# Making the normed rows ahead of the experts on ScalarE instead of VectorE

### What is the reference?

```python
def _layernorm(x, axis=-1, eps=1e-05):
    m = jnp.mean(x, axis=axis, keepdims=True)
    v = jnp.var(x, axis=axis, keepdims=True)
    return (x - m) / jnp.sqrt(v + eps)
...
    def _L0_ffn_ref(x, Wr, br, W1, b1, W2, b2):
        probs = jax.nn.softmax(x @ Wr + br, axis=-1)
        ...
        gate = probs * keep                                  # top-p over the experts
        h = jax.nn.relu(jnp.einsum('bth,ehf->betf', x, W1) + b1[None, :, None, :])
        y = jnp.einsum('betf,efh->beth', h, W2) + b2[None, :, None, :]
        return jnp.einsum('bte,beth->bth', gate, y)
    x = L0_attn_out
    x = x + _L0_attn_ref(_layernorm(x, axis=-1), ...)
    x = x + _L0_ffn_ref(_layernorm(x, axis=-1), ...)
    return x
```

### What was edited?

Stage 4 of the preparation no longer makes the four tiles of normed rows on VectorE as (x - mean) * r. VectorE makes one small tile of offsets, -mean * r (128 x 4), and signals it; ScalarE waits for that signal and makes the four tiles as r * x + offset, at the same unit of its own list at which VectorE had them. TensorE's wait for the rows is the same semaphore as before. Ahead of the first slot, ScalarE has its stage 4 directly before its stage 5.

```diff
-        mr_ = {k: sb("m_" + k, [P, TILES]) for k in ("ve", "r", "q", "mx", "sum", "rs")}
+        mr_ = {k: sb("m_" + k, [P, TILES]) for k in ("ve", "r", "q", "nm", "mx", "sum", "rs")}
...
         m = {k: sem("moe_" + k) for k in
-             ("link", "xn", "xnT_ps", ...
+             ("link", "cols", "xn", "xnT_ps", ...
...
             def prep_at(u, n, h):                     # ScalarE
 
+                if u == 4:
+                    act.wait_ge(m["cols"], done(n, h))
+                    for i in range(TILES):
+                        last = act.activation(xn[h][:, i, :], xg(n, h)[:, i, :], ACT.Identity, scale=mr_["r"][:, i:i + 1],
+                                              bias=mr_["nm"][:, i:i + 1])
+                    last.then_inc(m["xn"], 1)
                 if u == 5:
                     act.wait_ge(m["xnT_ps"], done(n, h))
                     act.activation(xp[h][:, 0, :, :], tl(PREP), ACT.Copy, scale=X_SCALE).then_inc(m["xhi"], 1)
...
             high_1(2)
+            prep_at(4, 0, 0)
             prep_at(5, 0, 0)
...
                 if u == 4:                            # VectorE
                     prior()
-                    for i in range(TILES):
-                        last = dve.tensor_scalar(xn[h][:, i, :], xg(n, h)[:, i, :], mmv[:, i, 0:1], mr_["r"][:, i:i + 1],
-                                                 ALU.subtract, ALU.mult)
-                    last.then_inc(m["xn"], 1)
+                    dve.scalar_tensor_tensor(r["nm"], mmv[:, :, 0], -1.0, r["r"], ALU.mult, ALU.mult).then_inc(m["cols"], 1)
```

More of the change, by code:

```diff
@@ L207, in preln_layer @@
         m = {k: sem("moe_" + k) for k in
-             ("link", "xn", "xnT_ps", "xhi", "xlo", "lg_ps", "lg", "e", "gate", "gT_ps", "gT", "b2_ps", "acc0",
+             ("link", "cols", "xn", "xnT_ps", "xhi", "xlo", "lg_ps", "lg", "e", "gate", "gT_ps", "gT", "b2_ps", "acc0",
               "up_ps", "hf", "hhi", "hlo", "dn_ps", "acc", "stored")}
```

### Where does the old version spend its time?

One profiled execution on the slowest core, in us unless ns is written; L12 is line 12 of the kernel. 1 busy time (PEld: TensorE's weight loads), 2 busy tenths in 40 slices (PEclk: granted clock), 3 DMA queues, 4 the chain that ended last, 5 costly groups with the idle time before them and its releaser, 6 DMA issues.

```text
span 565.3 us, 13673 instructions
## 1 busy us (share of the span) xinstructions
PE 513.6 (91%) x5115; PEld 400.5 (71%) x5115; DVE 419.6 (74%) x1191; ACT 424.2 (75%) x787; POOL 205.9 (36%) x496
## 2 busy tenths in 40 slices
PE   6967978997999899998999799989999899989996
PEld 5857965785688567875788578866787578756775
DVE  5766577788786968777776878686877786778675
ACT  1575549877786689677976798668967797679894
POOL 6028320287048800882068503880088100000000
PEclk8798797999999999999999999999999999999999
DMA  7810000100020001000020002000100000000000
GB/s 220 240 47 1 11 0 1 43 2 1 10 63 1 2 12 43 20 3 10 6 57 1 10 3 63 1 3 10 43 20 2 11 1 20 2 1 2 20 1 20
DMA packets 25201, 14.53 MB, mean 26 GB/s; under 512 B 9608, under 2 KB 23216, under 8 KB 25136
## 3 DMA queue, kind: packets, MB, share of 16 engines
q1 hardware_dynamic: 24784, 13.52, 9.2%
q10 hardware_dynamic: 352, 0.15, 0.1%
HBM read 10.65 MB, written 3.02 MB: 24 GB/s over the span
## 4 chain that ended last, share of the span: by engine, by line
PE 72%; DVE 15%; ACT 7%; issue 4%; DMA 1%; DVEq 0%; ACTq 0%
PE bank L1433 23%; PE bank L1420 22%; DVE hp L1077 6%; PE bank L1300 3%; ACT hp L618 3%; ACT w1f L614 2%; PE bank L1320 2%; PE bank L1338 2%; PE bank L1410 2%; PE bank L1241 1%; PE bank L1214 1%; PE bank L1341 1%; PE bank L1259 1%; PE bank L1322 1%; PE bank L1330 1%
## 5 line engine op out<-in xcount | busy, mean ns | idle before, releaser
L1077 DVE TENSOR_TENSOR hp<-w1f,hp 128x512 f16<-128x512 f32 x256 | 179.0, 699 | 90.1 <-ACT hp L618 89.4
L1420 PEld LDWEIGHTS bank<-w2p,hp 128*128 128x128 f16 x3072 | 192.4, 98 | 71.3 <-issue 10.7
L614 ACT ACTIVATE w1f<-bank,b1s 128x512 f32<-128x512 f32 x256 | 177.6, 694 | 66.1 <-PE bank L1433 59.9
L1420 PE MATMUL bank<-w2p,hp 128*128 128x128 f16 x3072 | 213.5, 219 | 8.1 <-DVE x_all L1058 8.1
L1433 PE MATMUL bank<-xp,w1p 128*128 128x512 f16 x768 | 209.6, 382 | 5.2 <-ACT hp L618 5.1
L618 ACT ACTIVATE hp<-bank,b1s 128x512 f16<-128x512 f32 x256 | 177.0, 691 | 0.0
L1433 PEld LDWEIGHTS bank<-xp,w1p 128*128 128x128 f16 x768 | 67.8, 98 | 43.4 <-ACT hp L618 6.5
L437 POOL TENSOR_TENSOR Yb<-Yb,Yt 128x120 f32<-128x120 f32 (+14 forms) x210 | 85.0, 405 | 16.5
L1058 DVE SCALAR_TENSOR_TENSOR x_all<-bank,gates,x_all 128x128 f32<-128x128 f32 x256 | 87.5, 344 | 3.5 <-PE bank L1420 1.8
L435 POOL TENSOR_TENSOR Yt<-Zb,Yb 128x120 f32<-128x120 f32 (+14 forms) x210 | 83.1, 396 | 16.5
L409 POOL TENSOR_TENSOR x_all<-Qs,x_all 128x512 f32<-128x512 f32 x6 | 7.7, 1282 | 158.2 <-ACT Qs L516 158.2
(11 more groups left out here) (210 smaller groups left out, 574.5 us busy)
## 6 DMA issues: line engine op xcount, KB each, us to landing
Zb<-lt_blocks SPq DMA_DIRECT2D x7, 512.0 KB, 4.4
x_all<-in_L_attn_out_dram SPq DMA_DIRECT2D x4, 512.0 KB, 5.6
w1f<-in_L_ffn_W_dram SPq DMA_DIRECT2D x1, 2048.0 KB, 10.7
w2f<-in_L_ffn_W_dram SPq DMA_DIRECT2D x8, 256.0 KB, 6.9
out_dram<-x_all SPq DMA_DIRECT2D x8, 256.0 KB, 2.3
lt_blocks<-LT SPq DMA_DIRECT2D x28, 16.0 KB, 1.5
x_blocks<-Yb SPq DMA_DIRECT2D x7, 64.0 KB, 1.5
XTD<-x_blocks SPq DMA_DIRECT2D x28, 16.0 KB, 1.7
```

The lines of the kernel that those rows point to most:

```text
L614: act.activation(hf[u % 2], bank[UP[u % 2]][:, :], ACT.Relu, bias=b1s[:, e, c:c + 1], scale=H_SCALE).then_inc(m["hf"], 1)
L1077: dve.tensor_tensor(hp[e % 2][:, 1, c, :], hf[u % 2], hp[e % 2][:, 0, c, :], ALU.subtract).then_inc(m["hlo"], 1)
L1420: ins = pe.matmul(tl(DOWN[e % 2])[:, i, :], hp[e % 2][:, a, c, i * P:(i + 1) * P], w2p[:, w, e, c, :], start=(c == 0 and j == 0), stop=(c ...
```

### How long did it take before?

| what | value |
|---|---|
| median of 3 runs | 566.28 us (564.53 to 566.79) |
| profiled execution, its own time | 566.99 us |
| profiled execution, span | 565.3 us |
| TensorE (PE) busy | 513.6 us, 91% |
| ScalarE (ACT) busy | 424.2 us, 75% |
| VectorE (DVE) busy | 419.6 us, 74% |
| GpSimd (POOL) busy | 205.9 us, 36% |
| share of the chain that ended last | PE 72%, DVE 15%, ACT 7%, issue 4% |

### Faster or slower?

Run time went up by 1.8%.

The changed kernel takes 574.89 us (median; 572.97 to 578.82), the kernel before 564.66 us beside it: a ratio of 1.018, with a 95% interval of 1.0141 to 1.022, so about 10 us slower. The profiled execution took 574.11 us, with a span of 572.4 us. The spans of the two traces lie only 7.1 us apart, because they began differently: in the first 78 us the mean granted clock of TensorE was 0.91 here and 0.85 in the trace of before. From the first group's router product to the last group's it is 436.1 us here (77.09 to 513.20) and 426.8 us before (79.30 to 506.08), so 9.3 us fall between those two points.

What follows compares the result with a forecast made beforehand. TensorE was taken to bound the slots: 0.7 + 0.6 = 1.3 us per slot, seven times 9 us, plus about 0.7 us for the first group, gave 566.3 + 9.8 = 576 us; with a little hidden, 575.5 us, range 571.5 to 580.

Steps and rivals of the forecast that it cites:

- Where the change acts, and its sign: In seven slots TensorE waits for the normed rows (13.7 us in all), so later rows slow the kernel; chance 0.89.
- The first term: In each slot's preparation, offset instruction plus four ScalarE copies replace 1.12 us of VectorE work: rows 0.7 us later.
- The second term: In each slot, ScalarE runs unit 24 before the float16 copy, so its low part and TensorE come 0.6 us later still.
- The third term: The first group's preparation, ahead of the slots, adds about 0.7 us.
- The other side: VectorE, relieved eight times, runs ahead and TensorE's other waits shrink equally: about 565 us; chance within 0.5% 0.07.

### Why the total came out, and which of its steps did not

The main cause of the 10 us is that the normed rows reach TensorE later, on the path that bounds the kernel, and that the longer stand of TensorE is often followed by a stretch at 1.2 instead of 2.4 GHz. By the runs about 4 us are the lateness and about 6 us the clock: with TensorE given spare products during its wait, the rows as late as in the changed kernel, the time was 569.01 us, against 574.89 us for the changed kernel and 564.94 us for the kernel before, timed beside it.

- **Where the change acts, and its sign.** The prediction said that TensorE stands for the normed rows once per slot (the stretch in which one group of rows runs through the experts), so that whatever makes them later is lost. Right: TensorE's wait for them grew from 13.7 to 18.8 us over seven slots. With the rows delayed by 0.8 us through spare VectorE work, ScalarE's list untouched, the kernel took 576.11 us, about as long as the changed one (574.89 us).
- **The first term, 0.7 us a slot for slower rows.** Right: an offset instruction 0.2 us apart from the root and four copies in 1.65 us, in place of 1.12 us. The rows were 0.73 us later (2.10 instead of 1.37 us from the last step of the root to the transposes). The trace has 478 ns for one copy and 0.39 us from one to the next. The Trainium skill, "ScalarE: Activation LUTs", section "What ACT_TABLE_LOAD costs", gives an activation as 186 ns + 0.833 ns a column, 93 ns more for each per-partition operand, and an overlap of about 93 ns in a row; the estimate by that page, 479 ns and 386 ns, agrees with the trace.
- **The second term, 0.6 us a slot from ScalarE's order, 4.2 us in all: this step failed.** In a unit (one of the 32 steps of a slot) ScalarE makes two activations, and one unit's two now stand between the rows and the rows' float16 copy. The step held that they would push that copy back by 0.6 us, and with it the copy's low part, which VectorE makes and TensorE already waited for. The copy did start later, but by 0.3 us (0.99 instead of 0.69 us behind the transposes), because the activations follow each other 0.57 us apart, and the first begins before the last copy's end. And the low part did not wait for the copy: it started 3.06 us behind the copy's end. Over the whole trace after, VectorE waited for the copy once, 2.8 us, in the first group, ahead of the slots. In the slots the low part stands behind VectorE's work on the units, which follows ScalarE's hidden values, and there ScalarE caught up: TensorE paces the units at 1.32 us, ScalarE needs about 1.15 us for one in a row, and by the second unit it was level again. At full clock the low part started 4.63 us and the router's product 5.37 us behind the transposes, as before (4.63 and 5.38 us), with the same wait of 0.77 us. TensorE's waits for the low part fell in sum from 5.8 to 4.8 us: three of the four slots with the low clock had shorter ones (0.46 to 0.65 us), and in one slot the kernel before had waited 1.14 us. ScalarE's order can cost, but beyond that slack: with ScalarE's four copies made beside VectorE's rows, so that ScalarE was released 0.7 us behind the rows, the product did come 0.6 us later in each slot, and that kernel took 570.60 us. With only two of the four copies on ScalarE and the rows on time the kernel took 564.22 us, no different from before.
- **The third term, 0.7 us for the first group, ahead of the slots: not borne out.** The kernel with spare products in the slots has the changed kernel's start, and in its trace TensorE did not wait for the first group's rows: their transposes started at 76.49 us, 0.1 us later than before (76.40 us), with the same mean clock of 0.85 up to there. In the trace of the changed kernel TensorE did wait for them, 1.12 us, but that execution was granted 0.91 in its start, and its transposes came at 74.15 us; there is no trace of the kernel before with such a start to set beside it.
- **What the sum left out: the clock.** The prediction priced TensorE's work at full clock throughout. In the profile after, four of seven preparations have a mean granted clock of 0.86 over 12 us, where before all have 1.00; each cost 1.5 us more from the transposes to the router's product (6.90 instead of 5.37 us), 6 us together. That the stand is its cause was shown by giving TensorE seven spare products ahead of each wait: the rows were as late, all seven windows were granted 1.00, and the time was 569.01 us, 5.9 us less than the changed kernel's.

  The Trainium skill, "TensorE: Matmul & The Clock Gate", section "Part 1: The HAM clock gate", says that a monitor of how busy TensorE has been sets its clock, and lists 1.2 GHz for an idle and 2.4 GHz for a busy engine. By that rule a longer stand can cost more than its length, and here the trace agrees: behind four of the seven stands the mean granted clock was 0.86.
- **Why the total was near nevertheless.** The sum stood 9.8 us above the kernel before, and the forecast of 575.5 us a little lower; about 4 us of the sum were for ScalarE's order and 0.7 us for the first group. The first of these came to nothing, the second to about 0.1 us, and the clock, which had no term, cost about 6 us. The one error filled the other's place: the sign and the first term were right for the reason given, but that the total came so close was luck.
- **The other side.** It was held possible that VectorE, rid of about 1 us eight times, would run ahead and shorten TensorE's other waits on it, so that nothing would be lost. This did not happen. VectorE did get less work (412.7 instead of 419.6 us), but its wait for ScalarE's activations grew from 89.4 to 104.8 us: it stood at that place anyway, and TensorE's waits for VectorE's gathers stayed at 6.3 us in the slots (6.7 us before).

What stays open: which of the stands is followed by the low clock and which not. Four of seven were in the one trace of the changed kernel, and the runs of that kernel lie 6 us apart. Nor is it shown why TensorE's clock in the start differs from one execution to another, which moves the time as well.

### What carries over to other kernels?

Moving work between engines that are equally busy in the mean is priced by the one wait at which its result ends: here 0.7 us of lateness in each of seven slots. Where TensorE stands at that wait, look at the granted clock behind it in the trace, window by window: a stand that grows by less than a microsecond cost more through the clock than through its length, and spare products during the wait gave back the clock's part, half of the work on each engine all of it. A delay of another engine behind the wait counted here only for what exceeded the slack with which it keeps up with TensorE; before such a delay is added to a sum, it is worth looking in the trace for who waits for the delayed instruction.

### What did the hardware show that was not expected?

- TensorE's clock fell behind stands of 2.5 to 3.5 us in nine of seventeen cases: four of seven with the change, five of seven with the rows made late on VectorE, and in none of the first slots of three other kernels (2.62 us in the kernel before). Behind stands of 1.8 to 1.9 us it fell in none of the other six slots of the kernel before, and in none with half of the rows on each engine. With the rows made by VectorE and ScalarE's copies kept but written aside, it fell behind two of six stands of 1.9 us. So the length of the stand alone does not decide it.
- An offset instruction costs 0.2 us where the next engine needs it, but hardly anything where it only stands between two instructions of VectorE: with the rows made by VectorE behind it, the rows' first instruction started 0.08 us behind it, and TensorE's wait was 14.2 us instead of 13.7 us.
